# One product in sixteen of two chunks per node group moved from VectorE to GpSimd

## What was changed

In the groups 1 to 9, the last product (path 15) of chunks 2 and 3 is no longer issued by VectorE. GpSimd issues it after its gathers for the next group, into the same place of the product buffer, once the buffer is free. A new semaphore, s_last_prod, counts these products; TensorE waits for it ahead of the scatter of such a chunk, and GpSimd and SyncE wait for it before they overwrite x1 and x2.

```diff
+POOL_PATH = CPATHS - 1
+POOL_CHUNKS = tuple(CHUNKS * w + c for w in range(1, NW) for c in (2, 3))
...
+                    if w >= 3:
+                        sp.wait_ge(s_last_prod, 2 * (w - 2))
                     load_edge_rows(w % 2, 3 * third, min(3 * third + 3, PER[w]))
...
             sp.wait_ge(s_prod, CHUNKS * (NW - 1))
+            sp.wait_ge(s_last_prod, 2 * (NW - 2))
...
+            pair_offs = [pool.alloc_register(f"pool_off{i}") for i in range(4)]
+            pool.wait_ge(s_poff, 1)
+            for c in (2, 3):
+                pool.load(pair_offs[2 * c - 4:2 * c - 2], poff[0:1, 32 * c + 2 * POOL_PATH:32 * c + 2 * POOL_PATH + 2])
+
+            def last_products(w):
+                b, n = w % 2, PER[w]
+                pool.wait_ge(s_x2[b], landed(w))
+                pool.wait_ge(s_x1[b], gathered(w))
+                for c in (2, 3):
+                    k = CHUNKS * w + c
+                    i1 = pool.snap(pair_offs[2 * c - 4], min_val=0, max_val=D - EXT)
+                    i2 = pool.snap(pair_offs[2 * c - 3], min_val=0, max_val=D - EXT)
+                    pool.wait_ge(s_chunk, k - 1)
+                    pool.tensor_tensor(prod[:, (k + 1) % 2, 0:n, EXT * POOL_PATH:EXT * POOL_PATH + EXT], x1[b][:, 0:n, bass.ds(i1, EXT)],
+                                       x2[b][:, 0:n, bass.ds(i2, EXT)], ALU.mult).then_inc(s_last_prod, 1)
+
...
+                if w >= 3:
+                    pool.wait_ge(s_last_prod, 2 * (w - 2))
                 gather_sources(w % 2, w * G, PER[w])
                 if w >= 2:
                     pool.tensor_copy(spare[:, 18 + w:19 + w], eps_c[0:1, :]).then_inc(s_turn, 1)
+                    last_products(w - 1)
+            last_products(NW - 1)
...
-                    ins = product(b, buf, p, PER[w])
+                    if not (k in POOL_CHUNKS and p == POOL_PATH):
+                        ins = product(b, buf, p, PER[w])
                 ins.then_inc(s_prod, 1)
...
                 pe.wait_ge(s_prod, k + 1)
+                if k in POOL_CHUNKS:
+                    pe.wait_ge(s_last_prod, 1 + POOL_CHUNKS.index(k))
```

More of the change, by code:

```diff
@@ L335, in gps_layer @@
         s_turn = sem("s_turn")
+        s_last_prod = sem("s_last_prod")
         s_raw = [sem(f"s_raw{i}") for i in range(2)]
```

## What the kernel has to compute

```python
x1 = x_nodes[src].reshape(-1, N_SEG, EXTENT)      # 16 segments of 32
x2 = x_edges.reshape(-1, N_SEG, EXTENT)
i1, i2, i3 = (path_indices[:, 0], path_indices[:, 1], path_indices[:, 2])
contrib = path_coeffs[None, :, None] * x1[:, i1, :] * x2[:, i2, :]
edge_out = zeros.at[:, i3, :].add(contrib)
out = zeros.at[dst].add(edge_out.reshape(-1, OP_SIZE))
...
x = x + gnn(layernorm(x)) + mix(layernorm(x))
x = x + moe(layernorm(x))
```

## Baseline

| of the kernel before | us |
|---|---|
| time, median of three | 1004.71 |
| profiled execution: its own time | 1006.34 |
| profiled execution: span | 1004.3 |
| VectorE busy in the span | 548.6 |
| GpSimd busy in the span | 284.1 |
| TensorE busy, from 50 to 350 us (300 us; edge stage and path sums) | 222.57 |
| TensorE busy, from 420 to 600 us (180 us; experts) | 180.00 |
| VectorE's idle time ahead of products, 60 to 250 us, until: another cause than a named one ("remote") | 8.2 |
| the same, until TensorE's scatter matmuls | 7.1 |
| the same, until nothing shown ("issue") | 5.1 |
| the same, until GpSimd's turn copy | 3.3 |

### Profiler output for the unedited kernel

The page is one execution under the profiler, slowest core; times in us unless marked ns, Lnnn a source line. Parts: engine busy times, 40 slices in busy tenths (PEclk is TensorE's granted clock), DMA queues, the critical chain, the costliest instruction groups (busy, mean ns, idle before and its releaser), DMA issues. The chain is left out here.

```text
span 1004.3 us, 21539 instructions
## 1 busy us (share of the span) xinstructions
PE 868.6 (86%) x7785; PEld 553.5 (55%) x7785; DVE 548.6 (55%) x1625; ACT 254.9 (25%) x573; POOL 284.1 (28%) x271
## 2 busy tenths in 40 slices
PE   2487997887578298999999999999999999999991
PEld 1243444544234196676656666766676666656661
DVE  7997889979797976323323333334233333333216
ACT  2111101212310132332322323233332332323231
POOL 4675332324300103222222323223222331222211
PEclk9999999999889679999999999999999999999996
DMA  8765576655568932889979999999989999999976
GB/s 278 254 187 193 165 242 215 203 196 193 166 169 303 373 109 74 307 308 358 403 298 315 368 409 411 408 390 376 401 324 341 353 414 407 370 379 364 406 284 264
DMA packets 76935, 300.75 MB, mean 299 GB/s; under 512 B 13730, under 2 KB 14119, under 8 KB 58548
## 3 DMA queue, kind: packets, MB, share of 16 engines
q1 hardware_dynamic: 57256, 254.21, 67.0%
q0 software_dynamic: 17280, 38.48, 11.7%
q10 hardware_dynamic: 2252, 6.06, 1.7%
HBM read 290.26 MB, written 26.62 MB: 316 GB/s over the span
## 5 line engine op out<-in xcount | busy, mean ns | idle before, releaser
L1237 DVE TENSOR_TENSOR arena<-arena 128x288 f32 (+1 forms) x640 | 236.1, 443 | 29.5 <-remote 9.8
L1877 PE MATMUL bank<-arena,low 128*64 128x256 f32 x2048 | 242.1, 385 | 0.2 <-issue 0.2
L1718 PE MATMUL bank<-arena,multi 128*32 128x256 f32 x1584 | 130.7, 419 | 67.1 <-DVE arena L1237 54.2
L1877 PEld LDWEIGHTS bank<-arena,low 128*64 128x64 f32 x2048 | 140.5, 137 | 74.7 <-issue 12.3
L1902 PE MATMUL bank<-arena,low 128*64 128x256 f32 x1392 | 161.2, 379 | 1.2 <-ACT low L993 1.1
L756 POOL DMA_INDIRECT low<-xr_d,idx x64 | 90.2, 1409 | 240.1 <-DVE place L1468 176.7
L760 POOL DMA_INDIRECT y_d<-low,place x64 | 67.3, 1052 | 257.8 <-ACT low L1000 173.6
L1718 PEld LDWEIGHTS bank<-arena,multi 128*32 128x32 f32 x1584 | 60.9, 119 | 131.4 <-issue 76.0
L1902 PEld LDWEIGHTS bank<-arena,low 128*64 128x64 f32 x1392 | 100.4, 137 | 51.3 <-ACT low L993 1.3
L693 POOL DMA_INDIRECT arena<-xn_d,ssel x79 | 106.6, 1350 | 37.1 <-issue 22.3
L1000 ACT ACTIVATE low<-bank,gcol 64x256 f32<-64x256 f32 x174 | 81.6, 469 | 105.6 <-PE bank L1902 104.5
(11 more groups left out here) (220 smaller groups left out, 709.2 us busy)
## 6 DMA issues: line engine op xcount, KB each, us to landing
arena<-in_L_ffn_Wg_dram SPq DMA_DIRECT2D x64, 1024.0 KB
arena<-in_L_ffn_Wu_dram SPq DMA_DIRECT2D x64, 1024.0 KB
arena<-in_L_ffn_Wd_dram SPq DMA_DIRECT2D x64, 1024.0 KB
arena<-in_edge_attr_dram SPq DMA_DIRECT2D x88, 256.0 KB
arena<-y_d SPq DMA_DIRECT2D x5, 1250.0 KB, 6.4
sums_d<-arena ACTq DMA_DIRECT2D x18, 256.0 KB
arena<-sums_d SPq DMA_DIRECT2D x4, 896.0 KB
arena<-in_L_mix_W_qkv_dram SPq DMA_DIRECT2D x2, 1024.0 KB, 18.8
```

Of the source, the lines that this page charges most:

```text
L1237: return dve.tensor_tensor(prod[:, buf, 0:n, EXT * p:EXT * p + EXT], x1[b][:, 0:n, bass.ds(i1, EXT)], x2[b][:, 0:n, bass.ds(i2, EXT)], ALU ...
L1718: ins = pe.matmul(bank[2 * b + c // 2][at:at + 32, 256 * (c % 2):256 * (c % 2) + 256], pair[:, pairs, i, 32 * s:32 * s + 32], prod[:, buf, ...
L1877: ins = pe.matmul(out_bank[64 * h:64 * h + 64, w * HF:(w + 1) * HF], xgT[:, b, k, 64 * o:64 * o + 64], gu[:, slot, w, k, h * HF:(h + 1) * HF],
```

## Forecast, written ahead of the run

VectorE was taken to pace the edge stage: 6.7 us relief against 11.7 us blocking gave +5.0 us net, about +2 after waits; side by side, near 1000 us. Forecast: no measurable change, 1006.5 us, between 998 and 1014.

## Measured

Slower: a run takes 0.74% more time than it did.

The changed kernel takes 1010.99 us (median of 14 runs, 1007.54 to 1019.24); the kernel before, on the same chips, 1003.74 us (median of 14). The ratio is 1.0074, with a 95% interval of 1.0047 to 1.01: slower by about 7.4 us. The run of 1019.24 us counts as slow and is not in the ratio.

A forecast was written before the change was run, and what follows sets the result against it.

The forecast's parts named there:

- three classes: Whole kernel's time: chances of faster 0.28, within 0.5% 0.44, slower 0.28.
- 6.7 us of relief: Edge stage, VectorE's queue: two products fewer in each of nine groups, at most 18 x 0.374 = 6.7 us.
- 11.7 us of blocking: Edge stage: if VectorE stands still during GpSimd's products, 18 x 0.65 = 11.7 us come back; blocking held at 6 in 10.
- VectorE sets the pace: Edge stage: VectorE's products take 236.1 us, TensorE waits 54.2 us for them; side by side, about 5 of 6.7 us arrive.
- The engines share a way of reading SBUF: GpSimd's one-element copy takes 0.18 us with VectorE idle, 0.32 us within its products, so reads seem to contend.
- A GpSimd product takes 0.65 us and blocks VectorE for all of it: Edge stage: 0.65 us assumed between bounds 0.29 and 1.45 us; 18 blocking products cost 11.7 us, +5.0 us net.
- GpSimd has ample time: Edge stage: gathers end near mid-group and 15 VectorE products (5.6 us) leave time, so TensorE shouldn't wait for the semaphore.
- Waits hide half of a net loss: Chunk starts: VectorE's waits for TensorE hide about half of the +5.0 us net, leaving +2 us.

## Review

### Why the prediction was right in its range and wrong in its steps

The prediction was no measurable change: 1006.5 us, between 998 and 1014. The kernel takes 1010.99 us, 0.74% slower (0.47 to 1.0%). The range held it, but the likeliest of its three classes did not. That the range held is in part luck: 6.7 us of relief were counted and none that could be measured arrived, 11.7 us of blocking were counted and VectorE's products became 6.1 us longer; the two errors offset each other.

The main cause: GpSimd's product reads two inputs from SBUF while VectorE's products do the same, and that costs the 0.74%, with no gain from VectorE's relief to set against it. With GpSimd filling the same place under the same waits, and reading nothing, the kernel takes 0.9997 of the time before (0.9976 to 1.0018). With the products made, but put where no engine reads them and TensorE does not wait for them, it takes 1.0051 (1.0024 to 1.0077). A fill is also shorter than a product that is free to run (0.33 us beside 0.79), and no longer instruction without reads was timed; but where the product became long, it was behind VectorE's products: 8.13 us in one place.

- *VectorE sets the pace, so that of 6.7 us taken from it 5 arrive, or half of the net.* This step failed. With the 18 products left out altogether the ratio was 0.9997 (0.9964 to 1.003). VectorE's products fell from 236.1 to 229.5 us, as forecast to 0.1 us, and its idle time ahead of them rose from 29.5 to 35.0 us. With four times as many left out, 26.1 us of relief gave 7.9 us. TensorE's 54.2 us of waiting for the products spoke for VectorE over the whole stage; but with the 18 left out, VectorE's five waits behind the relieved chunks, ahead of the second chunk of the next group, came to 15.2 us after 9.8. By the kernel they are waits for TensorE's count of scattered chunks; what holds that count back is not shown.
- *The engines share a way of reading SBUF.* This held, in both directions. The one-element copy had shown only GpSimd waiting; with products, VectorE waits too, and its products took 6.1 us more in sum. The Trainium skill (SBUF — State Buffer, Who interferes with whom) says that such a VectorE instruction contends with a GpSimd instruction that reads SBUF and not with one that only writes it. The runs agree on both: 229.9 us of products beside fills, 235.6 beside GpSimd products.
- *A GpSimd product takes 0.65 us and blocks VectorE for all of it, 11.7 us.* Mis-sized. Where it starts ahead of VectorE it takes 0.79 us, but over all VectorE loses 0.35 us for each (5.6 us for 16). For the rest it is GpSimd that stands.
- *GpSimd has ample time, so TensorE shouldn't wait for the new semaphore.* This failed. A product that meets VectorE in a run of queued products can end only behind the run: 8.13 us in one place, and 11.43 us for the last two, where TensorE then waited 6.43 us. TensorE waited 3.3 us more for the first product, as the gathers ahead of it ended late; with the fill it waited 2.8 us there too. What TensorE's waits are worth in time is not settled: 1.0074 for the whole change beside 1.0051 with TensorE not waiting, and the intervals overlap.
- *Waits hide half of a net loss.* Not so, as far as is shown. The relief vanished in waits, the loss arrived: between the kernel without the products and the one with them put aside, VectorE's product time differs by 5.6 us and the median by 5.7. That the two are so close may be chance, for the reason at the end of the next paragraph.

What stays open is the way by which the loss reaches the end. VectorE's total product time with GpSimd's products put aside (235.1 us) is that of the kernel before (236.1), so its load alone doesn't make the loss. In the traces the turn signal, the one-element copy that GpSimd issues behind its products and VectorE waits for, adds 1.5 us of waiting, and TensorE's pauses shift by more than that from one execution to the next. In the profiled executions most of the loss is there when the edge stage ends: the first load of the experts' weights starts at 308.93 us without the products, 310.56 before, 318.04 with the products put aside and 319.94 with the change, and from there to the end it is 691.2 to 693.7 us in all four. With the fill it starts at 315.49, and the rest takes 687.3. No run separated the hold-up of VectorE from the lateness of what stands behind the product on GpSimd. And in the execution with the products put aside VectorE stood 4.81 us for TensorE ahead of any GpSimd product, which the execution without them does not have.

### What to carry to other kernels

Before work is taken from an engine, leave it out and time that: here leaving 6.6 us of products out gave 0.9997 of the time (0.9964 to 1.003). VectorE's two-input products and GpSimd's product, which reads SBUF too, did not run in parallel here, however free GpSimd was: 0.79 us alone, 2.14 us on average. A GpSimd instruction that only writes ran beside them at no cost. Within VectorE products that follow each other without a pause, a short GpSimd product can end as late as they do, and what waits for it, or stands behind it on GpSimd, moves by that much.

### What was not expected of the hardware

VectorE's queued products can keep GpSimd's read out to their end: of two GpSimd products that take 0.79 us each when free, the pair took 14.75 us, from 73.06 to 87.81, behind the rest of a run of 42 VectorE products that ended at 86.40. Yet one that started 1.9 us into a run of 15 was through in 1.06 us; what decides was not tested. Where both start together GpSimd gets through in 1.09 us and VectorE's 15 products take 6.22 us instead of 5.62. TensorE's matmuls came in groups of four or five, up to 1.4 us from start to start, while gathers and edge loads ran, and VectorE stood for up to 6.34 us meanwhile; what the matmuls wait for, and whether they are what VectorE waited for, the profile doesn't show, and it wasn't tested.
